# Eight heads convolved directly instead of sixteen, a fourth scan unit, and the tiles of the projection in pairs

**Profiler page.** One profiled execution on the slowest core, in us unless ns is written; L12 is line 12 of the kernel. 1 busy time (PEld: TensorE's weight loads), 2 busy tenths in 40 slices (PEclk: granted clock), 3 DMA queues, 4 the chain that ended last, 5 costly groups with the idle time before them and its releaser, 6 DMA issues.

```text
span 338.2 us, 5482 instructions
## 1 busy us (share of the span) xinstructions
PE 320.9 (95%) x1870; PEld 270.6 (80%) x1870; DVE 265.1 (78%) x441; ACT 131.1 (39%) x238; POOL 4.7 (1%) x18
## 2 busy tenths in 40 slices
PE   0697999999999999999999999999999999999996
PEld 0496999999999989778787788787788787788784
DVE  6998699799999998799499399399399398398540
ACT  5989758955433367411311211211221132032011
POOL 0400000000000000000000000000000000000000
PEclk9999999999999999999999999999999999999999
DMA  7900997039836345034233233233333323323011
GB/s 242 423 11 5 322 297 255 2 89 372 313 104 243 132 121 190 0 114 136 85 101 124 93 119 98 97 120 105 110 110 109 124 78 109 124 93 122 3 62 62
DMA packets 23595, 45.81 MB, mean 135 GB/s; under 512 B 2764, under 2 KB 13468, under 8 KB 22174
## 3 DMA queue, kind: packets, MB, share of 16 engines
q1 hardware_dynamic: 23362, 45.37, 39.7%
q10 hardware_dynamic: 220, 0.28, 0.2%
HBM read 37.15 MB, written 8.50 MB: 135 GB/s over the span
## 4 chain that ended last, share of the span: by engine, by line
PE 81%; DVE 12%; ACT 4%; issue 1%; DMA 1%; DVEq 0%; ACTq 0%
PE psU L603 18%; PE psU L598 18%; PE psU L612 18%; PE psY L492 7%; PE psU L449 5%; PE psV L435 3%; PE psV L535 3%; PE psY L585 2%; PE psU L616 2%; PE psY L522 2%; PE psY L527 2%; ACT w_hi L686 2%; DVE st L936 1%; DVE sx L934 1%; DVE sa L931 1%; DVE sx L933 1%
## 5 line engine op out<-in xcount | busy, mean ns | idle before, releaser
L818 ACT ACTIVATE res<-psU 128x512 f32<-128x512 f32 x32 | 19.2, 600 | 136.5 <-PE psU L616 136.5
L612 PE MATMUL psU<-w_lo,xs_hi 128*128 128x512 f32 x256 | 64.9, 395 | 0.0
L603 PE MATMUL psU<-w_hi,xs_lo 128*128 128x512 f32 x256 | 64.4, 398 | 0.0
L598 PE MATMUL psU<-w_hi,xs_hi 128*128 128x512 f32 x256 | 62.4, 395 | 0.4 <-ACT xs_hi L837 0.4
L598 PEld LDWEIGHTS psU<-w_hi,xs_hi 128*128 128x128 f32 x256 | 47.9, 187 | 12.4 <-issue 0.8
L612 PEld LDWEIGHTS psU<-w_lo,xs_hi 128*128 128x128 f32 x256 | 48.1, 188 | 11.7
L603 PEld LDWEIGHTS psU<-w_hi,xs_lo 128*128 128x128 f32 x256 | 47.3, 187 | 12.6 <-issue 1.6
L492 PEld LDWEIGHTS psY<-x,window 128*128 128x128 f32 x256 | 36.5, 191 | 1.6 <-issue 0.8
L492 PE MATMUL psY<-x,window 128*128 128x256 f32 (+7 forms) x256 | 37.8, 307 | 0.0
L1195 DVE COPY h_sum<-psY 32x128 f32<-32x128 f32 x16 | 4.5, 279 | 37.0 <-PE psY L585 36.7
L1164 DVE TENSOR_TENSOR zt<-x,mask 128x1024 f32 (+1 forms) x15 | 30.0, 2001 | 0.4
(11 more groups left out here) (144 smaller groups left out, 379.8 us busy)
## 6 DMA issues: line engine op xcount, KB each, us to landing
x<-xT SPq DMA_DIRECT2D x8, 1024.0 KB, 9.5
window<-kdir SPq DMA_DIRECT2D x16, 512.0 KB, 5.6
xt<-xB SPq DMA_DIRECT2D x16, 512.0 KB, 3.3
out<-res SPq DMA_DIRECT2D x32, 256.0 KB, 2.0
toep<-kpad SPq DMA_DIRECT2D x6, 512.0 KB, 8.4
w_raw<-wT SPq DMA_DIRECT2D x1, 2048.0 KB, 16.1
w_raw<-wT SPq DMA_DIRECT2D x2, 1024.0 KB, 4.7
a_raw<-loraA SPq DMA_DIRECT2D x32, 64.0 KB, 1.8
```

Of the source, the lines that this page charges most:

```text
L598: pe.matmul(acc[:, cols], xs_hi[u][:, c, :], w_hi[:, c, cols], start=(c == 0), stop=False)
L603: pe.matmul(acc[:, cols], xs_lo[u][:, c, :], w_hi[:, c, cols], start=False, stop=False)
L612: pe.matmul(acc[:, cols], xs_hi[u][:, c, :], w_lo[:, c, cols], start=False, stop=False)
```

**Starting point.**

| what | value |
| --- | --- |
| time, median of 3 runs | 339.16 us (339.11 to 339.68) |
| the profiled execution's own time | 340.06 us |
| its span | 338.2 us |
| granted TensorE clock over the span | 1.0 of full speed |
| TensorE matmuls busy | 320.9 us (95%) |
| VectorE busy | 265.1 us (78%) |
| ScalarE busy | 131.1 us (39%) |
| busy from 80 to 120 us: TensorE, VectorE | 40.0 us, 38.63 us |
| local products of group 7 (`last_local`), 16 matmul records | 3.6 us |
| a scan's operation of 16 heads, 512 elements | 0.69 us |
| first operation of the second and of the third scan | 68.13 us, 97.19 us |
| first matmul of the first tile | 138.47 us |
| first matmul of two tiles two apart | 163.28 us, 187.82 us |

**Task.**

```python
# x: (32, 64, 1024): batch, heads, length
K = 2 * real(einsum('hn,hnl->hl', Ct, exp(dtA * arange(1024))))    # 64 modes for each head
y = irfft(rfft(x, 2048) * rfft(K, 2048))[..., :1024] + x * D       # causal convolution along the length
x = x + y * (arange(1024) < length[:, None])                       # mask by each batch's length
A, Bm = lora_As[adapter_mapping], lora_Bs[adapter_mapping]         # rank 16, by batch
x = x + (x @ W.T + b) + 2 * ((x @ A) @ Bm)                         # 1024 x 1024 weights
```

**Change tried.** Group 1 goes by states, so one group of 8 heads is convolved directly and seven have states. They are scanned in the units (1, 2), (3, 4), (5, 6) and (7). The order of TensorE, ScalarE and VectorE ahead of the tiles is rearranged for it. The low parts of the weights, except group 2's, are made behind the fourth scan: those of 3 and 0 between the first masked rows, the others after the second tile's inputs. The tiles go in pairs: both products by w_hi for two tiles, then the product by w_lo for both. ScalarE instead of VectorE makes the two copies of b_raw into b_stk.

```diff
@@ -81,7 +81,7 @@
 
 
 def conv_then_lora(nc, xT, xB, par, dvec, lens, slots, wT, bias2, loraA, loraB, consts, out):
-    ND_DIR = 2
+    ND_DIR = 1
     HD = ND_DIR * G
     kpad = nc.dram_tensor("kpad", [2, G, 2 * Q], F32, kind="Internal").ap()
     kdir = nc.dram_tensor("kdir", [HD, Q + L], F32, kind="Internal").ap()
@@ -255,23 +255,26 @@
         out_stored = [sem(f"out_stored{u}") for u in range(2)]
 
 
-        UNITS = ((2, 3), (4, 5), (6, 7))
-        SLOT = (None, None, 2, 3, 0, 1, 2, 3)
-        UNIT_OF = (None, None, 0, 0, 1, 1, 2, 2)
-        PB = (1, 1, 0, 2, 3, 4, 1, 0)
+        UNITS = ((1, 2), (3, 4), (5, 6), (7,))
+        SLOT = (None, 0, 1, 2, 3, 0, 1, 2)
+        UNIT_OF = (None, 0, 0, 1, 1, 2, 2, 3)
+        PB = (4, 1, 0, 2, 3, 4, 1, 0)
         STEPS = 5 * (ND - 2)
 
-        GEN = (2, 0, 3, 4, 5, 1, 6, 7)
+        def scan_done(g):
+            return STEPS * (UNIT_OF[g] + 1)
+
+        GEN = (1, 0, 2, 3, 4, 5, 6, 7)
         gen_at = {q: k for k, q in enumerate(GEN)}
 
-        KS = (0, 2, 3, 4, 5, 1, 6, 7)
+        KS = (0, 1, 2, 3, 4, 5, 6, 7)
         k_at = {q: k for k, q in enumerate(KS)}
         K_DMAS = tuple(4 if q < ND_DIR else 1 for q in KS)
 
         def k_kept(q):
             return 16 * sum(K_DMAS[k_at[q] % 2:k_at[q] + 1:2])
 
-        YS = [(g, r) for g in (0, 2, 3, 1, 4, 5, 6, 7) for r in range(4)]
+        YS = [(g, r) for g in range(NG) for r in range(4)]
         y_at = {pair: k for k, pair in enumerate(YS)}
 
         def y_done(g):
...
@@ -395,25 +391,26 @@
             sp.wait_ge(y_ready, y_done(6))
             load_ab(1, 1)
 
-            def tile(t, u, last=False):
-                if not last:
-
-                    sp.wait_ge(a_ready, t + 1)
-                    sp.wait_ge(b_ready, t + 1)
-                    load_ab(t + 2, u)
-                    sp.wait_ge(h_ready, t + 1)
-                    sp.wait_ge(xs_lo_ready, t + 1)
-                    load_xt(t + 2, u)
+            def store_out(t, u):
                 for half in range(2):
                     sp.wait_ge(out_taken, t * 2 + 4 + half + 1)
                     cols = slice(512 * half, 512 * half + 512)
                     sp.dma_start(out[bass.ds(t * P, P), cols], res[u][:, cols]).then_inc(out_stored[u], 16)
 
             with sp.Fori(0, NT // 2 - 1) as i:
+                t = i * 2
                 for u in range(2):
-                    tile(i * 2 + u, u)
+                    sp.wait_ge(h_ready, t + u + 1)
+                    sp.wait_ge(xs_lo_ready, t + u + 1)
+                    load_xt(t + u + 2, u)
+                for u in range(2):
+                    sp.wait_ge(a_ready, t + u + 1)
+                    sp.wait_ge(b_ready, t + u + 1)
+                    load_ab(t + u + 2, u)
+                for u in range(2):
+                    store_out(t + u, u)
             for u in range(2):
-                tile(NT - 2 + u, u, last=True)
+                store_out(NT - 2 + u, u)
             for u in range(2):
                 sp.wait_ge(out_stored[u], 32 * (NT // 2 + 1))
 
...
@@ -533,38 +530,42 @@
             pe.wait_ge(lam_args, 1)
             for _ in range(WARM):
                 pe.matmul(psV[:, 0, 0:256], cst[:, C_EYE:C_EYE + P], cst[:, 0:256], start=True, stop=True)
-            make_v(2, 0)
-            inject(2)
-            make_k_direct(0, 2)
+            make_v(1, 0)
+            inject(1)
+            make_k_direct(0, 1)
             for _ in range(WARM_GAP):
                 pe.matmul(psY[:, 1, 0:256], cst[:, C_EYE:C_EYE + P], cst[:, 0:256], start=True, stop=True)
-            make_v(3, 1)
+            make_v(2, 1)
+            inject(2)
+            make_k(1, 2)
+            make_k(2, 2)
+            direct(0, 0)
+            make_v(3, 3)
+            direct(0, 1)
             inject(3)
-            make_k(2, 3)
             make_k(3, 3)
-            direct(0, 0)
-            make_v(4, 3)
-            direct(0, 1)
+            direct(0, 2)
+            make_v(4, 4)
+            direct(0, 3)
             inject(4)
             make_k(4, 4)
-            direct(0, 2)
-            make_v(5, 4)
-            direct(0, 3)
+            outputs(1, range(0, 3))
+            make_v(5, 5)
+            outputs(1, range(3, YQ))
+            outputs(2, range(0, 1))
             inject(5)
             make_k(5, 5)
-            make_k_direct(1, 5)
-            outputs(2)
-            outputs(3, range(0, 3))
+            outputs(2, range(1, 3))
             make_v(6, 6)
-            outputs(3, range(3, YQ))
+            outputs(2, range(3, YQ))
             inject(6)
             make_k(6, 6)
-            direct(1, 0)
+            outputs(3, range(0, 2))
             make_v(7, 7)
+            outputs(3, range(2, 3))
             inject(7)
             make_k(7, 7)
-            for r in range(1, YQ):
-                direct(1, r)
+            outputs(3, range(3, YQ))
             outputs(4)
             outputs(5)
             outputs(6)
...
@@ -587,39 +588,47 @@
                                    start=(c < CG), stop=(c >= ND - CG))
                 mm.then_inc(h_ready, 1)
 
-            def tile(t, u):
-                acc = psU[:, 4 * u:4 * u + 4, :].rearrange("p a f -> p (a f)")
-                halves = (slice(0, 512), slice(512, 1024))
+            halves = (slice(0, 512), slice(512, 1024))
+
+            def acc(u, cols):
+                return psU[:, 4 * u:4 * u + 4, :].rearrange("p a f -> p (a f)")[:, cols]
+
+            def by_w_hi(t, u):
 
                 pe.wait_ge(xs_hi_ready, t + 1)
                 pe.wait_ge(out_taken, t * 2 + 2)
                 for cols in halves:
                     for c in range(ND):
-                        pe.matmul(acc[:, cols], xs_hi[u][:, c, :], w_hi[:, c, cols], start=(c == 0), stop=False)
+                        pe.matmul(acc(u, cols), xs_hi[u][:, c, :], w_hi[:, c, cols], start=(c == 0), stop=False)
 
                 pe.wait_ge(xs_lo_ready, t + 1)
                 for half, cols in enumerate(halves):
                     for c in range(ND):
-                        pe.matmul(acc[:, cols], xs_lo[u][:, c, :], w_hi[:, c, cols], start=False, stop=False)
+                        pe.matmul(acc(u, cols), xs_lo[u][:, c, :], w_hi[:, c, cols], start=False, stop=False)
                     if half == 0 and u == 0:
                         pe.wait_ge(a_ready, t + 2)
                         pe.wait_ge(x1_ready, t + 1)
                         lora_h(0)
                         lora_h(1)
-                pe.wait_ge(w_lo_ready, NG)
+
+            def by_w_lo(t, u):
                 for half, cols in enumerate(halves):
-                    for c in range(ND):
-                        pe.matmul(acc[:, cols], xs_hi[u][:, c, :], w_lo[:, c, cols], start=False, stop=False)
+                    for c in split_at:
+                        if half == 0 and u == 0:
+                            pe.wait_ge(w_lo_ready, split_at[c] + 1)
+                        pe.matmul(acc(u, cols), xs_hi[u][:, c, :], w_lo[:, c, cols], start=False, stop=False)
                     if half == 0:
                         pe.wait_ge(h_step, t * HS + HS)
                         pe.wait_ge(b_ready, t + 1)
-                    pe.matmul(acc[:, cols], h_stk[u][:, :], b_stk[u][:, cols],
+                    pe.matmul(acc(u, cols), h_stk[u][:, :], b_stk[u][:, cols],
                               start=False, stop=True).then_inc(out_ready, 1)
 
             pe.wait_ge(w_hi_ready, NG)
             with pe.Fori(0, NT // 2) as i:
                 for u in range(2):
-                    tile(i * 2 + u, u)
+                    by_w_hi(i * 2 + u, u)
+                for u in range(2):
+                    by_w_lo(i * 2 + u, u)
 
 
         @block.scalar
...
@@ -804,6 +820,12 @@
                 act.wait_ge(x1_ready, t)
                 act.activation(xs_hi[u][:].rearrange("p d f -> p (d f)"),
                                xt[u][:].rearrange("p d b h -> p (d b h)"), ACT.Copy).then_inc(xs_hi_ready, 1)
+
+            def copy_b(u, i):
+
+                act.wait_ge(in_b[u], i * 32 + 32)
+                act.activation(b_stk[u][0:32, :], b_raw[u][:], ACT.Copy).then_inc(b_hi_ready, 1)
+                act.activation(b_stk[u][32:64, :], b_raw[u][:], ACT.Copy).then_inc(b_hi_ready, 1)
 
             def gather_a(t, u, i):
...
@@ -838,14 +860,18 @@
                            xt[0][:, :, :, LATE:H], ACT.Copy).then_inc(xs_hi_ready, 1)
             take_y(NG - 1, YQ - 2)
             take_y(NG - 1, YQ - 1)
+            copy_b(0, 0)
+            split_x(1, 1)
+            gather_a(1, 1, 0)
+            copy_b(1, 0)
             with act.Fori(0, NT // 2 - 1) as i:
+                t = i * 2
                 for u in range(2):
-                    t = i * 2 + u
-                    gather_a(t + 1, 1 - u, i + u)
-                    split_x(t + 1, 1 - u)
-                    take(t, u, i)
-            split_x(NT - 1, 1)
-            gather_a(NT - 1, 1, NT // 2 - 1)
+                    take(t + u, u, i)
```

(236 more changed lines are left out.)

1 line of the change is left out of this document (removed).

**Effect.** New time over old: 1.0136, so slower.

The kernel after takes 344.05 us (343.98 to 344.32, 4 runs) against 339.42 us before (339.11 to 339.71, 4 runs): a ratio of 1.0136, with a 95% interval of 1.0124 to 1.0148. It is slower by 4.6 us.

What follows compares the result with a forecast made beforehand. Ahead of the tiles TensorE is nearly gapless but VectorE is as full and holds the start; the first tile 4.5 us later gives 339.2 + 4.5 = 343.7 us. Predicted: 343.6 us, range 341.3 to 345.8 us.

Steps and rivals of the forecast that it cites:

- TensorE saves work: Ahead of the tiles: eight heads by states, about 1.5 us each instead of 2.33 us, free about 6.5 us of TensorE.
- The scans hold it: Ahead of group 3's and group 5's outputs: TensorE waits about 3 us and 6 us for scans, spending its gain.
- The fourth scan takes 13.5 us: On VectorE behind the third scan: 30 dependent operations on 256 elements, 0.45 us each with the step between, 13.5 us.
- The masked rows at 136.2 us, the first tile at about 143 us, 4.5 us later: End of VectorE's path: masked rows at 132.0 - 8.4 - 0.9 + 13.5 = 136.2 us, first tile about 143 us against 138.5.
- The step that missed: Start of the tiles: VectorE's queue sets it, TensorE's 6.5 us gain being spent in waits of 3 and 6 us.
- In the tiles nothing is gained: In the tile loop: a pair takes 24.5 us of TensorE in either order; VectorE's casts given to ScalarE bounded nothing.

**Why the prediction was right.**

The prediction was 343.6 us, slower with a chance of 0.83; 344.05 us was measured. The main cause is that the change takes TensorE work out of a stretch in which VectorE is as full (busy 38.6 of the 40 us from 80 to 120 us before), and puts a fourth scan of 13.5 us into VectorE's queue. TensorE saved 7.0 us ahead of the tiles and waited 7.9 us for scans and evictions, and the fourth scan then held the first tile back further. With one operation in five left out of every scan the changed kernel took 333.1 us, 11 us less than with all, and the waits of TensorE for scans went from 4.8 to 0.4 us. With the pairs of tiles alone the kernel before took 339.8 us, a ratio of 1.0004, so the loss lies ahead of the tiles, in the heads that went from direct convolution to states and in the order of VectorE's work that goes with them. No run separates these two.

The time from the first direct convolution to the first tile leaves out the difference of up to 1 us between launches at the opening. One trace of each kernel gives:

| kernel | from the first direct convolution to the first tile |
| --- | --- |
| before | 100.7 us |
| before, with the tiles in pairs | 100.6 us |
| after | 105.6 us |
| after, TensorE's wait for the third scan filled with matmuls, clock at 1.00 | 105.4 us |
| after, fourth scan left out | 102.7 us |
| after, fourth scan left out and the wait filled | 102.8 us |
| after, one operation in five left out of every scan | 94.1 us |

So of the 4.9 us about 2.2 us come on TensorE's own path, whose waits are more than its savings, 2.6 us more from VectorE's path with the fourth scan in it, and 0.1 us from the clock.

- *TensorE saves work.* About 6.5 us were expected. From the first direct convolution to the first tile eight heads' direct products take, from start to start, 8 x 13.82/6 = 18.4 us; their replacement takes 1.8 us (input matrices), 3.1 us (injection) and 6.5 us (outputs), 11.4 us in all. That is 7.0 us less, so the estimate was a little low.
- *The scans hold it.* Waits of about 3 us for the second scan and 6 us for the third were forecast. They were 1.2 and 3.7 us. Part of what was missing stood ahead of them, in 0.9 and 2.1 us of waits for ScalarE's evictions that the forecast did not have: at 107 us ScalarE stood behind the high part of a weight block that itself waited for VectorE's identity add inside the scan. Together 7.9 us, against 9 us.
- *The fourth scan takes 13.5 us.* It ran from 120.93 to 135.56 us with one w_lo product of 1.13 us in it: 13.5 us. Its operations took 0.42 us as the mask's did. The Trainium skill, "VectorE: DVE Perf Modes", section "The TRN2 errata", gives (N + 151)/0.96 ns for a float32 tensor_tensor; the estimate from this formula is 0.424 us for 256 elements. The trace agrees, with 0.42 to 0.43 us.
- *The masked rows at 136.2 us, the first tile at about 143 us, 4.5 us later.* They were at 135.64 and 142.46 us, 4.0 us later; the span's other 0.3 us came behind. The forecast's own terms add up to 142.6 us, which it rounded to 143. Counted from the first direct convolution the first tile came 4.9 us later, since the profiled launch of the changed kernel had reached it 0.9 us sooner.
- *The step that missed: TensorE's clock, and with it a second path.* The forecast let VectorE alone hold the start. By its terms, 9 us of waits against 6.5 us saved, TensorE would have been through 2 us ahead of VectorE, and it never counted the clock. Without a slow stretch TensorE's path was indeed shorter than VectorE's, 102.8 against 105.4 us. But in the trace of the changed kernel TensorE ran at 0.50 of its clock behind the 3.7 us wait until 125 us, and four heads took 6.4 us where they take 3.2 us. That put TensorE's path level with VectorE's: VectorE waited 0.16 us for it at the end. With the fourth scan left out the kernel took 341.2 to 341.4 us in three launches and 343.4 and 343.9 us in two; with TensorE's wait filled, which kept the clock up, it took 343.9 to 346.2 us; with both, 341.5 to 342.9 us. That the slow stretch only reached VectorE's path and did not pass it was luck, and the total was right with it. The other three launches of the changed kernel had a mean granted clock of 0.995 instead of 0.990, so they lost less to it, and still took 343.98 to 344.10 us against 344.32 us, which fits VectorE's path holding the start there, as forecast; no trace of them was taken.
- *In the tiles nothing is gained.* Six pairs take 147.28 us before and 147.39 us after, though VectorE is busy 97.6 instead of 109.9 us in them.

TensorE's account of the stretch closes to half a microsecond: 7.0 us less work, about 8.3 us more idle between starts of matmuls and 3.1 us at the lower clock make +4.4 us of the measured +4.9 us.

What stays open is why two launches without the fourth scan took 343.4 and 343.9 us. Their mean granted clock was that of the other three, 0.994 to 0.995; where in them the slow stretch stood, and how long their opening took, was not recorded.

**What to carry to other kernels.**

Work that needs no other engine also fills the time in which the bounding engine would otherwise wait. Before moving such work to a form that leans on another engine, add up that engine's queue over the same stretch, and ask which product can still run when its result is late. Here the direct heads were TensorE's work without a scan ahead of it, and a saving of 7 us turned into 8 us of waits. When two paths end within 0.2 us of each other, shorten each alone and both together, and compare from a common point inside the trace: filling TensorE's wait shortened the stretch by 0.1 us, although 3.1 us had been lost there. Before moving work away, look whether the engine would stand idle in its place: moving 2.3 us of VectorE's work behind the first tiles' inputs left a hole of 1.99 us where it had stood, made it late in the first pair of tiles, and cost 3.2 us.

**What was not expected of the hardware.**

Idle times of TensorE of 1.8 to 3.7 us in a stretch that is otherwise dense were followed by a granted clock of 0.50 for 3 to 6 us, but not after the same wait in every launch. With the same TensorE program up to that point the clock fell behind the wait at 107 to 109.6 us in the trace without the fourth scan and behind the one at 115 to 119 us in the trace of the changed kernel. In the first the slow stretch ended in a wait and cost nothing; in the second it made TensorE's path 3.1 us longer. Nine matmuls on constants in the wait for the third scan kept the granted clock at 1.00 from 110 to 143 us; behind the next wait, of 2.4 us, it fell to 0.50. The Trainium skill, "TensorE: Matmul & The Clock Gate", Part 1, says that "the default state is throttled, and activity releases the throttle", and that the count of slow matmuls at a kernel's start differs between runs of one kernel. These traces agree with the first in what the filled wait did, and show such a difference between launches in the middle of a kernel too.
